# Expert tiles with the tokens as the stationary operand, in two column halves of TensorE's array

## What was changed

Gate and up now have the tokens (`xx`) as the stationary operand, in two halves of 64 slots that write the partitions 0 to 63 and 64 to 127 of the same bank, and the weights stream: for each of four slices of the width, 256 columns with gate and up next to each other. The result has the slots on the partitions. So silu(gate)*up has to be transposed for down (`turn_hidden`), and VectorE copies it to SBUF (`hidden_turned`, tile `hT`). Down too is done as two halves of 64 slots. TensorE's order in iteration i becomes `turn_hidden(i - 1)`, `up_tile(i)`, `turn_tile(i + 1)`, `unit`, `down_tile(i - 1)`. The weights are laid out accordingly on the host; their bytes are the same.

```diff
+        hT = [cut(work, 7168 + 128 * i, [128]) for i in range(2)]
...
             def hidden(t):
                 e.wait_ge(S("eS"), t + 1)
                 if t >= 2:
+                    e.wait_ge(S("eHT"), t - 1)
+                e.tensor_tensor(hh[t % 2], sg[t % 2], bank[4 + t % 2][:, 128:256], ALU.mult).then_inc(S("eH"), 1)
+
+            def hidden_turned(t):
+                e.wait_ge(S("eHT"), t + 1)
+                if t >= 2:
                     e.wait_ge(S("eY"), t - 1)
-                e.tensor_tensor(hh[t % 2], sg[t % 2], bank[4 + t % 2][:, 128:256], ALU.mult).then_inc(S("eH"), 1)
+                e.tensor_copy(hT[t % 2], bank[4 + t % 2][:, 256:384]).then_inc(S("eHX"), 1)
...
             def iteration(i):
+                if i:
+                    hidden_turned(i - 1)
                 if i < NTILE:
                     hidden(i)
...
-                for m in range(2):
-                    for k in range(4):
-                        i = e.matmul(pb[:, 128 * m:128 * m + 128],
-                                     w[:, 512 * m + 128 * k:512 * m + 128 * k + 128], xx[:, k, :], start=k == 0,
-                                     stop=k == 3)
+                for k in range(4):
+                    for c in range(2):
+                        i = e.matmul(pb[64 * c:64 * c + 64, 0:256], xx[:, k, 64 * c:64 * c + 64],
+                                     w[:, 256 * k:256 * k + 256], start=k == 0, stop=k == 3)
                 i.then_inc(S("eG"), 1)
 
-            def down_tile(t):
+            def turn_hidden(t):
                 e.wait_ge(S("eH"), t + 1)
                 if t >= 2:
+                    e.wait_ge(S("eHX"), t - 1)
+                e.transpose(bank[4 + t % 2][:, 256:384], hh[t % 2], p("ident")).then_inc(S("eHT"), 1)
+
+            def down_tile(t):
+                e.wait_ge(S("eHX"), t + 1)
+                if t >= 2:
                     e.wait_ge(S("eE"), t - 1)
-                e.matmul(bank[6 + t % 2][:, :], hh[t % 2], W[t % NW][:, 1024:1536], start=True,
-                         stop=True).then_inc(S("eY"), 1)
+                for c in range(2):
+                    i = e.matmul(bank[6 + t % 2][64 * c:64 * c + 64, :], hT[t % 2][:, 64 * c:64 * c + 64],
+                                 W[t % NW][:, 1024:1536], start=True, stop=True)
+                i.then_inc(S("eY"), 1)
 
             def iteration(i):
+                if i:
+                    turn_hidden(i - 1)
+                if i < NTILE:
+                    up_tile(i)
                 if i + 1 < NTILE:
                     turn_tile(i + 1)
-                if i < NTILE:
-                    up_tile(i)
```

More of the change, by code:

```diff
@@ L1210 @@
                                          Sd.reshape(2, 4, 128, 512).transpose(0, 2, 1, 3)], 2))
-    wex = np.concatenate([a["L0_ffn_Wg"].reshape(64, 128, 512), a["L0_ffn_Wu"].reshape(64, 128, 512),
-                          a["L0_ffn_Wd"]], 2)
+    up = np.stack([a["L0_ffn_Wg"].reshape(64, 128, 4, 128), a["L0_ffn_Wu"].reshape(64, 128, 4, 128)], 3)
+    wex = np.concatenate([up.reshape(64, 128, 1024), a["L0_ffn_Wd"]], 2)
     tok = np.ascontiguousarray((np.arange(128)[:, None] + 128 * np.arange(NT)[None]).astype(np.int32))
```

## The program it belongs to

```python
_, topk_idx = jax.lax.top_k(logits + router_bias, K)          # K = 4 of E = 64
...
g = jnp.einsum('nd,edf->enf', flat, Wg)                       # d = 512, f = 128
u = jnp.einsum('nd,edf->enf', flat, Wu)
h = jax.nn.silu(g) * u
hw = h * combine.T[:, :, None]
out = jnp.einsum('enf,efd->nd', hw, Wd)
for i in range(Sg.shape[0]):                                  # the shared experts
    sh = jax.nn.silu(flat @ Sg[i]) * (flat @ Su[i])
    out = out + sh @ Sd[i]
```

## Baseline

| what | value |
|---|---|
| median of 3 runs | 914.64 us (913.12 to 918.15) |
| the profiled execution, its time and its span | 918.57 us, 916.8 us |
| TensorE's busy share of the span | 88% |
| mean granted clock of TensorE | 0.942 |
| gate and up, L1123: passes, busy | 1568, 192.2 us |
| down, L1132: passes, busy | 194, 99.3 us |
| TensorE's shares of the chain that ended last, L1123, L1132 | 13%, 6% |
| waits of weight loads and matmuls of L1123 for the expert's weights | 9.9 us, 7.8 us |

### One profiled run, no edit

How to read it: one execution, slowest core, us unless ns; L and a number is a source line. 1 busy time by engine, 2 the same in 40 slices (tenths; PEclk the granted TensorE clock), 3 DMA queues, 4 the chain that set the end, 5 groups by cost and what they waited for, 6 DMA issues and landing times.

```text
span 916.8 us, 10396 instructions
## 1 busy us (share of the span) xinstructions
PE 802.5 (88%) x3556; PEld 500.3 (55%) x3556; DVE 336.7 (37%) x723; ACT 198.0 (22%) x388; POOL 250.5 (27%) x283
## 2 busy tenths in 40 slices
PE   6999478989999887399999999999999999299693
PEld 2555244554544332147777777777777677244241
DVE  4445515636349811012322222222223222107636
ACT  3664235421201000012222222222212122000000
POOL 0000100101003877212222222222222122046773
PEclk9999779989999988699999999999999999789897
DMA  9569910100000000057999999999999999745874
GB/s 367 225 195 289 291 62 1 46 1 25 22 0 2 0 1 0 3 206 279 354 356 357 346 356 363 342 369 328 324 306 345 295 311 293 222 127 172 247 233 140
DMA packets 84142, 188.01 MB, mean 205 GB/s; under 512 B 8608, under 2 KB 40992, under 8 KB 83696
## 3 DMA queue, kind: packets, MB, share of 16 engines
q1 hardware_dynamic: 68656, 143.52, 44.6%
q0 software_dynamic: 15280, 43.37, 15.2%
q10 hardware_dynamic: 144, 0.33, 0.1%
HBM read 136.76 MB, written 50.43 MB: 204 GB/s over the span
## 4 chain that ended last, share of the span: by engine, by line
PE 48%; DMA 14%; issue 9%; DVE 8%; another core or an unknown queue 3%; POOL 2%; SPq 1%; ACT 1%; DVEq 0%; POOLq 0%
PE bank L1051 16%; PE bank L1123 13%; DMA yd<-work 9%; PE bank L1132 6%; PE bank L1058 5%; DVE acc L919 3%; PE bank L960 3%; PE bank L984 3%; DMA wall<-wex_in 3%; DMA work<-yd,sloti 2%; PE bank L1024 1%; POOL work L424 1%; DMA xgall<-xnd,table 1%; SPq L295 1%
## 5 line engine op out<-in xcount | busy, mean ns | idle before, releaser
L1123 PE MATMUL bank<-work,wall 128*128 128x128 f32 x1568 | 192.2, 276 | 8.3 <-DMA wall<-wex_in 7.8
L1123 PEld LDWEIGHTS bank<-work,wall 128*128 128x128 f32 x1568 | 183.7, 192 | 10.4 <-DMA wall<-wex_in 9.9
L1051 PE MATMUL bank<-xTm,shw 128*128 128x512 f32 x384 | 176.3, 613 | 9.0 <-DVE hsm L746 6.5
L376 POOL DMA_INDIRECT xgall<-xnd,table x101 | 95.7, 948 | 309.4 <-PE bank L960 290.4
L1051 PEld LDWEIGHTS bank<-xTm,shw 128*128 128x128 f32 x384 | 73.8, 197 | 96.9 <-issue 85.5
L1058 PE MATMUL bank<-shw,hsm 128*128 128x512 f32 x192 | 94.3, 637 | 33.7 <-DVE acc L757 20.8
L890 DVE TENSOR_TENSOR work<-work,bank 128x128 f32<-128x128 f32 x98 | 28.2, 287 | 209.0 <-ACT work L573 207.2
L1132 PE MATMUL bank<-wall,work 128*128 128x512 f32 x194 | 99.3, 593 | 0.0
L566 ACT ACTIVATE work<-bank 128x512 f32<-128x512 f32 x99 | 59.0, 597 | 147.7 <-PE bank L960 147.7
L960 PEld LDWEIGHTS bank<-par_sb,xgall 128*128 128x128 f32 x396 | 62.1, 202 | 46.4 <-issue 43.7
L1058 PEld LDWEIGHTS bank<-shw,hsm 128*128 128x128 f32 x192 | 38.8, 205 | 84.5 <-issue 61.9
(11 more groups left out here) (157 smaller groups left out, 575.0 us busy)
## 6 DMA issues: line engine op xcount, KB each, us to landing
wall<-wex_in SPq DMA_DIRECT2D x101, 768.0 KB
yd<-work SPq DMA_DIRECT2D x97, 256.0 KB
yd<-table SPq DMA_DIRECT2D x4, 4032.0 KB, 30.4
shw<-wsh_in SPq DMA_DIRECT2D x2, 3072.0 KB, 21.3
acc<-x_in SPq DMA_DIRECT2D x4, 1024.0 KB, 12.0
out<-acc SPq DMA_DIRECT2D x16, 256.0 KB
xnd<-work SPq DMA_DIRECT2D x2, 1024.0 KB, 4.3
xnd<-wall SPq DMA_DIRECT2D x2, 1024.0 KB, 8.5
```

What stands on the lines that cost most here:

```text
L376: e.indirect_dma_start(xg[t % NG][:, :], None, xnd.ap()[:, :], bass.IndirectOffsetOnAxis(ap=table[:, t:t + 1], axis=0)).then_inc(S(f"d_g{t ...
L1051: t = e.matmul(pb[:, :], shw[:, s, int(kind == "up"), k, 128 * c:128 * c + 128], xT[b][:, k, :], start=k == 0, stop=k == 3)
L1123: i = e.matmul(pb[:, 128 * m:128 * m + 128], w[:, 512 * m + 128 * k:512 * m + 128 * k + 128], xx[:, k, :], start=k == 0, stop=k == 3)
```

## Forecast, written ahead of the run

TensorE was taken to bound the routed experts' stage: a tile 0.96 us longer (0.75 with a shared piece), 90 us over 97 tiles, less some 10 of weight waits; 915 + 80 = 995 us, between 940 and 1,185.

## Measured

The edit cost 9.1% of the run time.

The changed kernel takes 1002.25 us (median of 10 runs, 996.8 to 1004.7), against 918.38 us of the kernel before in the same number of runs (911.59 to 923.01). The ratio is 1.091, with a 95% interval of 1.0875 to 1.0946: 84 us slower.

The account below looks back on a forecast made before the run.

Parts of the forecast that it names:

- the predicted tile: Plain tile of the routed experts: 2.0 + 0.46 + 1.49 + 0.12 = 4.07 us, 0.96 more than before.
- odd half passes: At the end of each group on TensorE, an odd half pass adds 0.2 us (gate and up) and 0.43 (down).
- TensorE bounds the stage: Routed experts: TensorE never rests, busy 99.45 us of 100; DMA engines at a share of 0.96.
- the halves run side by side: Gate, up, down: doubled columns cost only odd half passes; otherwise tile 5.9 us, kernel about 1,180, three chances in ten.
- The wait: TensorE's hidden transpose waits for silu(gate)*up, behind ScalarE's 0.60 us copy: path 1.49 us, down fills 1.29.
- the path from the end of the transposes to the hidden transpose: Over ScalarE and VectorE: 0.20 + 0.60 + 0.03 + 0.28 + 0.03 + 0.29 + 0.06 = 1.49 us.
- The extra transpose: One more transpose on TensorE in each tile, of silu(gate)*up, adds 0.12 us.
- The relief for the transfers: Transfers get slack, so some 10 us of present waits for weights go.

Follow-up runs that it names:

- the run at full width: Changed kernel with its TensorE order kept, but gate, up and down with the full 128 slots as stationary operand; 957.19 us, ratio 1.0426.

## Review

### Why the prediction was right in its time and wrong in its terms

The main cause of the measured 84 us is that TensorE changes between passes of full and of half width four times in a tile, at some 0.15 to 0.18 us a change, together about 0.66 us of a tile. The order of TensorE's work shows it. With the halves kept and ScalarE's silu put ahead of its copy, TensorE waits for nothing and has four changes: 3.83 us for a plain tile (one without a piece of the shared experts) and 981.65 us for the kernel. With the halves kept and TensorE's order of before, it waits for nothing either and has two changes: 3.53 us and 957.69 us. With the full 128 slots as the stationary operand and TensorE's order of before, so without changes and without waits, but with the tokens still stationary, the weights streaming and the product transposed back, the kernel took 919.84 us against 918.71 before. That kernel has 3.17 us a tile; the one with halves, four changes and no wait has 3.83. The second cause is a wait of TensorE for silu(gate)*up: with ScalarE's silu put ahead of its copy a tile fell from 4.06 to 3.83 us and the kernel from 1002.25 to 981.65 us.

Point by point:

- The predicted time, 995 us, and the predicted tile, 4.07 us, came close to the measured 1002.25 and 4.06. That is luck in part. The sum added 0.63 us a tile for odd half passes (0.2 for gate and up, 0.43 for down) that did not occur, and nothing for the changes of width, which cost 0.66.
- That TensorE bounds the stage and that the halves run side by side was right. Two passes of down, of 512 columns each, started within 0.09 us, and gate and up took 1.88 us with twice the streamed columns, not 3.6. The Trainium skill's page "TensorE: Matmul & The Clock Gate", section "Measured speedup vs the span model", states 2.38 times for three column tiles; the trace agrees in kind, for two column halves of 64, with four passes of down in 1.01 us where two took 0.86.
- The odd half pass, which was to lengthen gate and up by 0.2 us and down by 0.43, failed. The four passes of down start in two pairs, so none runs alone at the end, and down took 1.01 us without a wait, not 1.29. Where gate and up is followed by down, both in halves, it took 1.78 us against 1.73 at full width.
- The wait was right in its place and in its cause, ScalarE's order. The prediction calls it the larger cost, but in its own sum the wait is 1.49 - 1.29 = 0.20 us of a tile, less than the 0.63 of the odd half passes. Measured were 0.23, also by two errors that offset each other: the path from the end of the transposes to the hidden transpose took 1.25 us, not 1.49, and down filled 1.01 of it, not 1.29. The path was shorter because ScalarE's copy began 0.11 us after down did, not 0.20, and the silu began 0.11 us before the copy's end.
- The step that was missing is the change of width. Nothing in the prediction priced it, and it is the largest term. The runs without a wait: 3.83 us for a tile with four changes, 3.53 with two, 3.17 at full width with none. At a change the next weight load started with its matmul (623.28 and 623.29 us in the kernel after), where without a change it started ahead, by 0.22 us at full width and by 0.21 us between two groups of half width. The Trainium skill's page "TensorEngine Tiling (Array Packing)", section "Key Properties", states that changing the tiling mode drains TensorE. The late loads and the cost by the number of changes are in line with that; a drain itself is not seen in the trace.
- The extra transpose, of silu(gate)*up, predicted at 0.12 us, took 0.11 without a change of width. Gate and up in 8 passes of 256 columns took 1.73 against 1.79 us in 16 passes of 128. Together that is 3.17 - 3.11 = 0.06 us a tile.
- The relief for the transfers came: their share fell from 0.96 to 0.85, and the 7.8 us that gate and up had waited for weights went, as predicted (some 10 us).

The sum with the measured terms: there are 97 tiles, of which 18 carry a piece of the shared experts and hide the wait; they have four changes as well. 97 x 0.66 = 64 us for the changes (with whatever the halves cost by themselves), 79 x 0.23 = 18 for the wait, 97 x 0.06 = 6 for the rest, less 8 of waits for weights: 80 us. Measured were 84.

What stays open: how much of the 0.66 us the halves cost by themselves, at most 0.06 if every change costs the 0.15 us of the two that the order took out; and what TensorE does inside a change. The traces show that the next load starts late, not whether that is all of it.

### What to carry to other kernels

Running two column halves of the array side by side only makes up for the second set of passes; here all 128 columns of the stationary operand were in use already, nothing was gained, and each change between half-width and full-width passes cost some 0.15 to 0.18 us, with groups of 0.1 to 1.8 us between the changes. If halves are needed, put the half-width groups next to each other: TensorE's order of before did that here, two changes less in each plain tile, and gained 24 us beyond the wait that it took away as well. And a step that is added between two engines is to be read with the queue of each: the silu stood behind a copy of 0.60 us that nobody needed yet, which cost 20.6 us; putting the silu first took that away with the same work.

### What the runs showed of the hardware that was not expected

- A change of width shows in no wait: TensorE is listed as busy for 97% of the stage, and for 100.00 of 100 us once the silu stood first. It is seen only in the distance between starts (0.47 to 0.67 us for the same four transposes) and in idle time of the weight loads whose releaser is "issue" (0.38 us ahead of the transposes).
- The passes of float32 matmuls in two halves start in pairs, two of down within 0.09 us and the other two some 0.5 us after the first, so that no half pass is left over. With a half-width group on one side and one of full width on the other, down took 0.96 us and gate and up 1.78, close to the 0.86 and 1.73 of the full width.
- ScalarE's silu began 0.10 us before the recorded end of the copy ahead of it in the run at full width, so a chain of two operations there is shorter than the sum of their durations.
